# Fillings and emptyings of banks placed apart in the order of steps of a decoder layer

### Which function is being tuned?

```python
q_full = jnp.concatenate([q_nope, q_pe], axis=-1)
k_full = jnp.concatenate([k_nope, jnp.broadcast_to(k_pe, (b, s, NH, DR))], axis=-1)
scale = 1.0 / math.sqrt(DN + DR)
scores = jnp.einsum('bqhd,bkhd->bhqk', q_full, k_full) * scale
pos = jnp.arange(s)
causal = pos[:, None] >= pos[None, :]
scores = jnp.where(causal[None, None], scores, jnp.asarray(-1e+30, scores.dtype))
probs = jax.nn.softmax(scores, axis=-1)
attn = jnp.einsum('bhqk,bkhd->bqhd', probs, v)
return attn.reshape(b, s, NH * DV) @ w_o
...
x = x + _L0_attn_ref(_layernorm(x, axis=-1), L0_attn_w_kv_a, L0_attn_q_a_gamma, L0_attn_w_qb, L0_attn_kv_a_gamma, L0_attn_w_kvb, L0_attn_w_o)
x = x + _L0_xattn_ref(_layernorm(x, axis=-1), fside_BxS2xS2_0, ctx_1024)
x = x + _L0_ffn_ref(_layernorm(x, axis=-1), L0_ffn_router_w, L0_ffn_e_bias, L0_ffn_W_gate, L0_ffn_W_up, L0_ffn_W_down, L0_ffn_shared_gate, L0_ffn_shared_up, L0_ffn_shared_down)
```

### What was edited?

A step whose name begins with a star is the second half of a step: TensorE walks the list without the starred steps, the other engines do the work of a starred step at the starred place and skip the unstarred one. Steps named in `SPLIT` get their starred half one place later (`place`), and in the slots by hand. The step `scores` of the other engines becomes two: `max` (VectorE, in the same slot, behind place 0, rope) and `exp` (ScalarE, in the next head's slot). The bank for transposed probabilities is gone: `probsT` takes its turn in the ring, which has the five banks 3 to 7 in attention. The arithmetic is the same. Not shown: the other `places[...].append` lines turned into `place(...)` in the same way, and the names of dropped semaphores.

```diff
--- before.py
+++ after.py
-BANK_S, BANK_PT, BANK_O, BANK_W = 0, 2, 3, 4
+BANK_S, BANK_O, BANK_W = 0, 2, 3
 NBANK = 8
 PT_DVE = 0
 
-EVEN_SLOT = ("scores", 0, "norm", 1, "q", "probsT", 2, "qT", 3)
-ODD_SLOT = ("norm", "scores", "rope", 0, "probsT", 1, "pv", 2, 3)
+
+
+SLOT = ("scores", "exp", "*pv", "*q", 0, "rope", "probsT", "max", "norm", 1, "*probsT", "qT", "pv", 2, "q", 3, "*qT")
+SPLIT = ("q", "qT", "probsT", "pv", "hT", "fused", "latT", "wx", "rwT", "shT", "x_T", "x_back", "x_qT", "x_mm",
+         "x_back2", "x_qT2", "x_mm2", "r_T", "r_logit")
...
+    def place(at, step):
+
+        places[at].append(step)
+        if step[0] in SPLIT:
+            places[at + 1].append(("*" + step[0],) + step[1:])
+
...
-        places[4 * NH * b + (WX_AT if b else WX_FIRST)].append(("wx", b))
+        place(4 * NH * b + (WX_AT if b else WX_FIRST), ("wx", b))
...
-        places[at + 5].append(("y_add", 2 * b + 1))
+        place(at, ("y_first", 2 * b))
...
-            places[at].append(late(kind, b))
...
     steps += [("attention",)]
     for hn in range(NHU):
         u = hn // 2 + ahead
-        for what in ODD_SLOT if hn % 2 else EVEN_SLOT:
+        for what in SLOT:
             if what in (0, 1, 2, 3):
                 steps += places[4 * hn + what]
-            elif what == "scores":
-                steps.append(("scores", hn))
-            elif what == "norm" and hn >= 1:
-                steps.append(("norm", hn - 1))
-            elif what == "probsT" and hn >= 3:
-                steps.append(("probsT", hn - 3))
-            elif what == "pv" and hn >= 5:
+            elif what in ("scores", "max"):
+                steps.append((what, hn))
+            elif what in ("exp", "norm") and hn >= 1:
+                steps.append((what, hn - 1))
+            elif what in ("probsT", "*probsT") and hn >= 3:
+                steps.append((what, hn - 3))
+            elif what == "pv" and hn % 2 and hn >= 5:
                 steps.append(("pv", (hn - 5) // 2))
-            elif what == "q" and u < len(units) and u % 2 == 0:
+            elif what == "*pv" and hn % 2 == 0 and hn >= 6:
+                steps.append(("*pv", (hn - 6) // 2))
+            elif what == "q" and hn % 4 == 2 and u < len(units):
                 steps.append(("q", units[u][0] // NJ, units[u][1]))
-            elif what == "rope" and u < len(units):
-                steps.append((what,) + units[u])
-            elif what == "qT" and u <= len(units):
-                steps.append(("qT",) + units[u - 1])
+            elif what == "*q" and hn % 4 == 3 and u < len(units):
+                steps.append(("*q", units[u][0] // NJ, units[u][1]))
+            elif what == "rope" and hn % 2 and u < len(units):
+                steps.append(("rope",) + units[u])
+            elif what in ("qT", "*qT") and hn % 2 == 0 and u <= len(units):
+                steps.append((what,) + units[u - 1])
...
-    steps += [("norm", NHU - 1), ("probsT", NHU - 3), ("y_first", 2 * b), ("probsT", NHU - 2),
-              ("pv", NHU // 2 - 2), ("y_first", 2 * b + 1), ("probsT", NHU - 1)]
-    steps += [step for step in left[:n] if step[0] != "r_logit"] + [("pv", NHU // 2 - 1), ("tail",)]
-    steps += [step for step in left[:n] if step[0] == "r_logit"]
+    steps += [("exp", NHU - 1), ("*pv", NHU // 2 - 3), ("norm", NHU - 1), ("probsT", NHU - 3), ("y_first", 2 * b),
+              ("*probsT", NHU - 3), ("probsT", NHU - 2), ("*probsT", NHU - 2),
+              ("pv", NHU // 2 - 2), ("*pv", NHU // 2 - 2), ("y_first", 2 * b + 1), ("probsT", NHU - 1),
+              ("*probsT", NHU - 1)]
+    steps += [step for step in left[:n] if step[0] not in ("r_logit", "*r_logit")]
+    steps += [("pv", NHU // 2 - 1), ("*pv", NHU // 2 - 1), ("tail",)]
+    steps += [step for step in left[:n] if step[0] in ("r_logit", "*r_logit")]
...
+def tensor_steps(steps):
+
+    return [step for step in steps if step[0][0] != "*"]
+
+
+def other_steps(steps):
+
+    later = {step for step in steps if step[0][0] == "*"}
+    kept = [step for step in steps if ("*" + step[0],) + step[1:] not in later]
+    return [(step[0].lstrip("*"),) + step[1:] for step in kept]
...
-    "qT": [("qT", 1)], "y_first": [("y", 1)],
+    "qT": [("qT", 1)], "probsT": [("probsT", 1)], "y_first": [("y", 1)],
...
     steps = plan()
-    ring = Ring(steps)
+    steps_te, steps = tensor_steps(steps), other_steps(steps)
+    ring = Ring(steps_te)
...
-        for step in steps:
+        for step in steps_te:
...
-            for step in steps:
+            for step in steps_te:
                 kind, a = step[0], step[1:]
...
                 elif kind == "probsT":
                     hn, = a
                     pe.wait_ge(sg["probs_normed"], hn + 1)
-                    if hn >= 1:
-                        pe.wait_ge(sg["probsT_copied"], hn)
+                    wait_empty(pe, step)
                     for i, block_ in enumerate((0, 2, 1)):
-                        last = turn(ps_pt[:, i * P:(i + 1) * P], probs[:, hn % 4, block_ * P:(block_ + 1) * P])
-                    last.then_inc(sg["probsT_done"], 1)
+                        last = turn(bank(step)[:, i * P:(i + 1) * P], probs[:, hn % 4, block_ * P:(block_ + 1) * P])
+                    fills(last, step)
                 elif kind == "pv":
 
                     pr, = a
                     b = pr // (NH // 2)
-                    pe.wait_ge(sg["probsT_copied"], 2 * pr + 2)
+                    for i in range(2):
+                        wait_emptied(pe, ("probsT", 2 * pr + i))
                     if pr % 2 == 0 and pr:
                         pe.wait_ge(sg["heads_copied"], pr // 2)
...
                 elif kind == "tail":
 
                     pe.wait_ge(sg["exp_done"], NHU)
-                    pe.wait_ge(sg["probsT_copied"], NHU)
                     pe.wait_ge(sg["heads_copied"], NHU // GH)
...
-                elif kind == "scores":
+                elif kind == "exp":
                     hn, = a
                     act.wait_ge(sg["max_ready"], hn + 1)
                     if hn >= 4:
-                        act.wait_ge(sg["probsT_done"], hn - 3)
+                        wait_filled(act, ("probsT", hn - 4))
...
                 elif kind == "probsT" and a[0] % 2 != PT_DVE:
                     hn, = a
-                    act.wait_ge(sg["probsT_done"], hn + 1)
+                    wait_filled(act, step)
                     if hn >= 4:
                         act.wait_ge(sg["heads_done"], hn // 2 - 1)
-                    copy(probsT[:, hn % 4, :], ps_pt[:, 0:384]).then_inc(sg["probsT_copied"], 1)
+                    empties(copy(probsT[:, hn % 4, :], bank(step)[:, 0:384]), step)
...
-                elif kind == "scores":
+                elif kind == "max":
                     hn, = a
                     dve.wait_ge(sg["scores_ready"], hn + 1)
...
                 elif kind == "probsT":
                     hn, = a
                     if hn % 2 == PT_DVE:
-                        dve.wait_ge(sg["probsT_done"], hn + 1)
+                        wait_filled(dve, step)
                         if hn >= 4:
                             dve.wait_ge(sg["heads_done"], hn // 2 - 1)
-                        v.tensor_copy(probsT[:, hn % 4, :], ps_pt[:, 0:384]).then_inc(sg["probsT_copied"], 1)
+                        empties(v.tensor_copy(probsT[:, hn % 4, :], bank(step)[:, 0:384]), step)
```

More of the change, by code:

```diff
@@ L126, in plan @@
     for p, at in zip((6, 7), PREP_AT):
-        places[at].append(("prepT", 2 * p))
-        places[at + 1].append(("prepT", 2 * p + 1))
-        places[at + 3].append(("prepM", p))
+        place(at, ("prepT", 2 * p))
+        place(at + 1, ("prepT", 2 * p + 1))
+        place(at + 3, ("prepM", p))
     for b, at in zip((1, 2, 3), FRONT_AT):
         if b > 1:
-            places[at - 4].append(("ln1_stats", b))
-            places[at - 2].append(("ln1_norm", b))
+            place(at - 4, ("ln1_stats", b))
+            place(at - 2, ("ln1_norm", b))
         for t in (2 * b, 2 * b + 1):
             for kind, gap in zip(("hT", "fused", "latents", "latT"), FRONT_GAPS):
-                places[at + gap].append((kind, t))
+                place(at + gap, (kind, t))
             at += FRONT_NEXT
@@ L151, in plan @@
         at = 4 * NH * (b + 1) + Y_AT
[L152 to L156, removed]
-        places[at + 5].append(("y_add", 2 * b + 1))
+        place(at, ("y_first", 2 * b))
+        place(at, ("y_last", 2 * b))
+        place(at + 2, ("y_add", 2 * b))
+        place(at + 4, ("y_first", 2 * b + 1))
+        place(at + 4, ("y_last", 2 * b + 1))
+        place(at + 5, ("y_add", 2 * b + 1))
         at += 6
@@ L163, in plan @@
                 break
-            places[at].append(late(kind, b))
-    places[4 * 5 + 1].append(("rwT",))
+            place(at, late(kind, b))
+    place(4 * 5 + 1, ("rwT",))
     for i in range(3):
-        places[4 * (6 + i) + 1].append(("shT", i))
+        place(4 * (6 + i) + 1, ("shT", i))
     steps += [("attention",)]
```

(5 more changed lines are left out.)

### Where does the old version spend its time?

One profiled execution on the slowest core, in us unless ns is written; L12 is line 12 of the kernel. 1 busy time (PEld: TensorE's weight loads), 2 busy tenths in 40 slices (PEclk: granted clock), 3 DMA queues, 4 the chain that ended last, 5 costly groups with the idle time before them and its releaser, 6 DMA issues.

```text
span 447.8 us, 6955 instructions
## 1 busy us (share of the span) xinstructions
PE 348.1 (78%) x2174; PEld 239.5 (53%) x2174; DVE 276.7 (62%) x968; ACT 178.0 (40%) x564; POOL 102.4 (23%) x146
## 2 busy tenths in 40 slices
PE   3299979779999988799788895779567642996990
PEld 2155656456576655566555664557455431553880
DVE  2036676566648797889888977663967660326233
ACT  2123557556636764436775235551133000243000
POOL 1102111222102011025312025200134043000773
PEclk9689999989999999999999899789889885899895
DMA  6999418602000000000000000521000004186353
GB/s 156 217 219 299 132 55 235 204 3 70 1 1 1 1 0 1 1 3 34 7 4 2 1 2 6 163 74 49 0 0 4 20 1 114 35 243 203 104 125 102
DMA packets 46568, 32.40 MB, mean 72 GB/s; under 512 B 9753, under 2 KB 45492, under 8 KB 46404
## 3 DMA queue, kind: packets, MB, share of 16 engines
q1 hardware_dynamic: 44036, 28.71, 24.3%
q0 software_dynamic: 2496, 3.25, 3.0%
HBM read 26.82 MB, written 8.84 MB: 80 GB/s over the span
## 4 chain that ended last, share of the span: by engine, by line
PE 33%; DVE 30%; issue 13%; DMA 6%; POOL 6%; ACT 6%; SPq 4%; another core or an unknown queue 1%; POOLq 0%; DVEq 0%; ACTq 0%
PE psum L599 21%; PE psum L608 8%; DMA region_b<-in_L_attn_w_o_dram 3%; PE psum L714 3%; DVE neg_max L1306 3%; POOL expert_rows L1701 2%; DVE region_t L1299 2%; DVE bn_stats L1206 2%; DVE neg_max L1305 1%; PE psum L712 1%; POOL rstd L1663 1%; SPq L503 1%; ACT region_t L1057 1%; DVE region_t L1314 1%
## 5 line engine op out<-in xcount | busy, mean ns | idle before, releaser
L1055 ACT ACTIVATE region_t<-psum,neg_max 128x128 f32<-128x128 f32 x64 | 23.8, 372 | 93.7 <-DVE neg_max L1306 93.4
L599 PE MATMUL psum<-region_c,region_h 128*128 128x512 f32 (+1 forms) x128 | 47.1, 617 | 0.0
L608 PE MATMUL psum<-consts,region_t 128*128 128x128 f32 x192 | 33.9, 287 | 15.4 <-ACT region_t L996 10.2
L608 PEld LDWEIGHTS psum<-consts,region_t 128*128 128x128 f32 x192 | 22.4, 144 | 36.2 <-DVE region_t L1299 21.2
L714 PE MATMUL psum<-region_h,region_b 128*128 128x256 f32 x128 | 39.2, 389 | 0.0
L1701 POOL DMA_INDIRECT expert_rows<-h_moe,slot_scatter x32 | 32.8, 1024 | 19.0 <-DVE slot_scatter L1554 11.4
L1305 DVE TENSOR_REDUCE neg_max<-psum 128x1 f32<-128x128 f32 x64 | 18.2, 285 | 29.2 <-PE psum L714 28.8
L1715 POOL DMA_INDIRECT region_b<-expert_out,slot_gather x20 | 20.3, 1017 | 47.8 <-DMA expert_out<-region_h 40.9
L599 PE MATMUL psum<-w_folded_out,region_g 128*128 128x256 f32 x128 | 30.4, 390 | 0.0
L1057 ACT ACTIVATE region_t<-psum,neg_max 128x256 f32<-128x256 f32 x64 | 30.2, 471 | 0.0
L1675 POOL TENSOR_TENSOR q_chunk<-q_chunk,q_rope_tmp 128x256 f32<-128x256 f32 x16 | 11.7, 728 | 80.3 <-DVE q_chunk L1289 80.3
(11 more groups left out here) (214 smaller groups left out, 755.7 us busy)
## 6 DMA issues: line engine op xcount, KB each, us to landing
region_a<-in_L_ffn_W_gate_dram SPq DMA_DIRECT2D x17, 128.0 KB, 2.5
region_a<-in_L_ffn_W_up_dram SPq DMA_DIRECT2D x17, 128.0 KB, 2.6
region_a<-in_L_ffn_W_down_dram SPq DMA_DIRECT2D x17, 128.0 KB, 2.6
region_b<-in_L_attn_w_o_dram SPq DMA_DIRECT2D x2, 1024.0 KB, 13.2
expert_out<-region_h SPq DMA_DIRECT2D x8, 256.0 KB, 2.9
expert_rows<-region_g SPq DMA_DIRECT2D x10, 132.5 KB, 4.0
region_b<-in_L_ffn_W_gate_dram SPq DMA_DIRECT2D x10, 128.0 KB, 2.5
region_b<-in_L_ffn_W_up_dram SPq DMA_DIRECT2D x10, 128.0 KB, 2.5
```

The lines of the kernel that those rows point to most:

```text
L599: return nc.tensor.matmul(out_, lhsT, rhs, start=first, stop=last)
L608: return nc.tensor.transpose(out_, in_, ident if idn is None else idn)
L1055: nc.scalar.activation(probs[:, hn % 4, 0:P], s[:, 0:P], ACT.Exp, bias=nmax[:, hn, 0:1], accum_out=sums[:, hn, 0:1])
```

### What were the times without the change?

| what | value |
|---|---|
| time, median of 3 | 449.76 us (447.66 to 520.81) |
| the profiled execution's own time / its span | 449.56 us / 447.8 us |
| busy of the span: TensorE (PE) | 348.1 us, 78% |
| VectorE (DVE) | 276.7 us, 62% |
| ScalarE (ACT) | 178.0 us, 40% |
| GpSimd (POOL) | 102.4 us, 23% |
| first and last row maxima start (attention) | 44.9 us and 298.5 us |
| chain that ended last, by engine | PE 33%, DVE 30%, issue 13%, DMA 6%, POOL 6%, ACT 6% |

### Did it help?

New time over old: 1.0077, so slower.

The changed kernel takes 453.3 us (median of 26 runs, 448.13 to 459.03) where the kernel before takes 448.84 us in the same sessions: 1.0077 times as long, 95% interval 1.0052 to 1.0103. It is slower by about 3.5 us. Ratios here compare undisturbed runs only, so they can differ a little from the ratio of two medians.

The account below looks back on a forecast made before the run. The prediction took no engine as full in attention: the lockstep of TensorE with VectorE and ScalarE held it. Terms: 449.8 - 10.2 - 5 + 3, about 438 us, with a range of 424 to 454 us.

Parts of the forecast that it names:

- So I take all of the 10.2 us off the path: Attention's probability transposes: waits for ScalarE's copies out of their one bank all vanish with five shared banks, saving 10.2 us.
- The 5 us from waits on the normalisation: Attention's probability transposes: about a quarter of their 21.2 us of waits for VectorE's normalisation goes, saving 5 us.
- The 3 us given back: Attention: new waits on shared banks and on the two score banks cost 3 us.
- The way to a slower time that I named: Odd heads: rope's products delay maxima 0.83 us, reaching score banks, costing 27 us, about 466 us; slower by over 2%: 0.16.
- the limit of the stretch from 150 to 250: Attention, 150 to 250 us: VectorE's routing chains, busy 41.8 and 42.5 of 50 us, are themselves the limit.

### Why was the prediction wrong?

I had forecast 438 us: 10.2 us saved at the one bank of transposed probabilities, where TensorE waited for ScalarE's copies, and 5 us of the 21.2 us of waits put down to VectorE's normalisation, less 3 us given back. Measured were 453.3 us, slower by 0.8% (0.5 to 1.0%).

**The main cause of the slowdown: the steps placed among the heads hand on their results one place later, which costs 1.1%, some 5 us; the stalls that it adds stand mainly in the cross block.** The change puts the emptying of two kinds of steps behind their filling: the placed steps (cross block, router and the next batch's front, at places 0 to 3) and the slots' own (probability transposes, their products, query projections and transposes). The four combinations, all with the later exponentials and the shared banks, as ratios to the kernel before:

| | placed steps emptied at once | placed steps emptied one place later |
|---|---|---|
| slots' steps emptied at once | 1.0019 (0.9978 to 1.0060) | 1.0130 (1.0067 to 1.0193) |
| slots' steps emptied later | 0.9966 (0.9922 to 1.0009) | 1.0077 (1.0052 to 1.0103), the change |

Emptying the placed steps later costs 1.0130/1.0019 = 1.011 and 1.0077/0.9966 = 1.011, some 5 us of 449 either way, and in neither row of the table do the two intervals overlap. (The upper row changes nothing but the placed steps. Lower left, the query projections are emptied at once too, and the query transposes' copy stands a little earlier.) The medians of all executions say the same: 1.0168 against 1.0032 above, 1.0099 against 0.9986 below. Emptying the slots' own steps later goes the other way by half a per cent, but there the intervals overlap. How the 5 us arise is seen in the changed kernel's timeline around one transpose of the cross block (start us, us, instruction):

```profile
...
235.70 0.39 PE L636 MATMUL psum<-ident_bf,q_bf 128*128 128x128 bf16 x4
...
237.44 0.59 ACT L1023 ACTIVATE region_g<-psum 128x512 f32<-128x512 f32 x1
...
237.92 0.60 ACT L1023 ACTIVATE qT_bf<-psum 128x512 bf16<-128x512 bf16 x1
...
238.57 0.11 PEld L627 LDWEIGHTS psum<-qT_bf 128*128 128x128 bf16 x2 [1.22 <-ACT qT_bf L1023]
238.58 0.39 PE L627 MATMUL psum<-qT_bf 128*128 128x256 bf16 x2 [0.99 <-ACT qT_bf L1023]
```

and at the same step in the kernel whose placed steps are emptied at once and whose slots' steps are emptied later (lower left):

```profile
...
232.75 0.39 PE L635 MATMUL psum<-ident_bf,q_bf 128*128 128x128 bf16 x4
...
233.20 0.60 ACT L1022 ACTIVATE qT_bf<-psum 128x512 bf16<-128x512 bf16 x1
...
234.13 0.21 PEld L626 LDWEIGHTS psum<-qT_bf 128*128 128x128 bf16 x2
234.24 0.38 PE L626 MATMUL psum<-qT_bf 128*128 128x256 bf16 x2
```

TensorE finishes the four transposes of `q_bf`, rounded inputs of the cross block, at 236.09 and 233.14; `qT_bf` are the copied transposes. In the changed kernel ScalarE copies them at 237.92, behind the exponentials and another copy, and the matmul that reads `qT_bf` stands idle for 0.99 us; in the other ScalarE copies at 233.20, and the matmul starts without a wait. The cross block is a serial chain through all engines, fixed to places in the list; a consumer keeps its place while its input comes a place later. Counted once, the stalls ahead of the four steps that transpose and multiply the rounded inputs (`x_qT`, `x_mm`, `x_qT2`, `x_mm2`) come to 8.5 us in the changed kernel and 4.8 us with the placed steps emptied at once; with the slots' steps emptied at once in both, to 8.1 and 3.5 us. That is 3.7 and 4.6 us. The first pair of traces is 4.4 us apart (453.61 and 449.17 us) and its stalls 3.8 us, nearly all of them here; the second is of executions 13.3 us apart (458.42 and 445.14), more than their kernels, so its share says less. Ahead of the router's transposes of `h_moe` the stalls are the same in either pair (1.6 and 1.6 us, 0.8 and 0.8), so the traces show no cost at that step.

**Why the expected gain did not come.** The step that failed is "So I take all of the 10.2 us off the path". The wait did go: none is left ahead of the transposes. But shared banks alone, with nothing else changed, gave 1.0008 (0.9952 to 1.0065), and with the later exponentials and the new order of the slots, but nothing emptied later, the time was 1.0019 (0.9978 to 1.0060). With the shared banks alone TensorE walked past the transposes and stopped at the product with the values (4.3 us more of stalls), which needs the same late copy, or a little later at the cross block (3.6 us more). In the three longest stalls of the kernel before, the copy is late because it stands behind exponentials whose maxima VectorE gives late, while it works for the router (two, 4.4 us) or the cross block (one, 2.5 us); the bank was where that showed. In the changed kernel the exponentials come a slot later, and still as much stall or more stands ahead of other steps. All stalls of TensorE from 44 to 308 us (stretches of over 0.25 us without weight load or matmul, counted once), with the time of the execution that was traced and the ratio of all runs:

| kernel | ahead of probability transposes, us | all, us | traced execution, us | ratio |
|---|---|---|---|---|
| before | 14.3 | 34.8 | 449.56 | 1 |
| shared banks alone | 2.1 | 32.7 | 443.93 | 1.0008 |
| changed, no placing apart | 0 | 33.9 | 445.14 | 1.0019 |
| changed, only slots' steps apart | 0 | 34.6 | 449.17 | 0.9966 |
| changed | 0 | 38.4 | 453.61 | 1.0077 |
| changed, only placed steps apart | 0 | 42.0 | 458.42 | 1.0130 |
| changed, exponentials in their own slot | 0 | 40.2 | 459.07 | 1.0201 |
| changed, rope and query transposes in old places | 0 | 42.2 | 454.96 | 1.0145 |

The sum, not the row that the change removes, goes roughly with the time, and best with that of the traced execution. The kernel with the exponentials in their own slot is slower than its sum tells: its TensorE is also busy longer than the changed kernel's (352.0 against 348.8 us), at a mean granted clock of 0.916 against 0.927.

**The 5 us from waits on the normalisation.** This term was counted from a row that had no stall of its own. The 21.2 us that the transposes' weight loads wait for VectorE's normalisation and the 10.2 us that their matmuls wait for ScalarE's copies are the same stalls, 14.25 us when counted once, and in all twelve the normalisation had long ended.

**The 3 us given back** for waits on the shared banks and the two score banks. The waits are there, and longer. Stalls ahead of scores were 0.6 us before and 2.3 us after. Ahead of query projections and query transposes four stalls, 5.3 us together, end 0.1 us behind the emptying of a shared bank; the kernel before has none there. So it is 1.7 + 5.3 = 7.0 us more of stalls where I had put 3. For one of them the weight load's row names another producer (changed kernel; start us, us, instruction):

```profile
...
226.64 0.72 POOL L1702 TENSOR_TENSOR q_chunk<-q_chunk,q_rope_tmp 128x256 f32<-128x256 f32 x1 [1.39 <-DVE q_chunk L1316]
...
227.66 0.55 DVE L1341 COPY region_t<-psum 128x384 f32<-128x384 f32 x1
...
228.33 0.42 PEld L636 LDWEIGHTS psum<-consts,q_chunk 128*128 128x128 f32 x4 [1.68 <-POOL q_chunk L1702]
228.36 0.63 PE L636 MATMUL psum<-consts,q_chunk 128*128 128x128 f32 x4 [1.47 <-DVE region_t L1341]
```

GpSimd's rope, to which the weight load's wait is put down, ended at 227.36; VectorE's copy of transposed probabilities out of a shared bank ended at 228.21, and the query transposes start at 228.33. With only the slots' steps emptied later these 5.3 us are the same, so they are part of why nothing was won, and not of why the changed kernel is slower than that one. The emptying of the placed steps one place later I did not price at all; it measured some 5 us, though the diff shows it on every placed step.

**The way to a slower time that I named**, rope's products ahead of the maxima reaching the score banks for up to 27 us, is not what happened: the stalls ahead of scores grew by 1.7 us in all.

The Trainium skill, Perfetto Trace Analysis, section "Optimizing Tensor Performance", advises that independent groups of matmuls rotate through different PSUM banks, so that emptying one overlaps the next. The traces here agree as to the stall at the bank (14.3 us before, 2.1 us with shared banks alone), but no time clear of noise was won by it: the ratio was 1.0008 (0.9952 to 1.0065).

What stays open: whether the shared banks alone win some us. The interval allows 2, and six of that kernel's eight executions ran at a mean granted clock of 0.905 to 0.918 and took 449.9 to 452.5 us, while the other two, at 0.921 and 0.930, took 444.0 us or less; the kernel before showed 0.919 to 0.931 beside them. Also, the query projections' later emptying was not tried apart from that of the placed steps, and no kernel was run with VectorE's router work spread out, so that this is the limit of the stretch from 150 to 250 is argued from the waits, not shown by taking it away.

### What carries over to other kernels?

Before counting a wait as gain, ask what the late producer is needed for next: if the engine's next steps hang on the same late engine, the stall moves a few instructions on, and removing the bank, the row or the order that showed it may win nothing, as here. Count matmul and weight load rows of one engine once. When fillings and emptyings are put apart in a common order, do it for steps whose consumer is far off, and leave serial chains emptied at once: here leaving the placed steps so was worth some 5 us, while putting the slots' steps apart won nothing clear of noise.

### What did the runs show that I had not expected?

A wait for several semaphores can be put down to a producer that had ended 4 to 11 us earlier: that was so for eleven of the twelve stalls ahead of transposes, which the row of weight loads gave to VectorE's normalisation. And a lower granted clock does not explain why emptying the placed steps later is slower. The stretches 150 to 200 and 200 to 250 ran at a mean of 0.97 in the changed kernel (1.00, that is 2.4 GHz, before), but so did those of the fastest kernel, whose placed steps are emptied at once (below), and the kernel with only the placed steps emptied later had 0.97 and 1.00. With the exponentials back in their own slot it may play a part: from 100 to 200 that kernel ran at 0.93 and 0.92, where the changed kernel had 1.00 and 0.97.

```profile
...
150.00:200.00 50.00, 43.63 (x279) 30.23 (x275) 40.48 (x155) 25.34 (x83) 6.93 (x14) 0.97 0.00 1
200.00:250.00 50.00, 40.62 (x273) 27.45 (x274) 38.60 (x129) 29.53 (x95) 15.46 (x19) 0.97 0.03 11
```
